# A fused vision-transformer tower: filler matmuls split at each layernorm's mean, second projections placed between first ones, running sums joined last

**Profile.** The page is one execution under the profiler, slowest core; times in us unless marked ns, Lnnn a source line. Parts: engine busy times, 40 slices in busy tenths (PEclk is TensorE's granted clock), DMA queues, the critical chain, the costliest instruction groups (busy, mean ns, idle before and its releaser), DMA issues.

```text
span 192.0 us, 3752 instructions; the slowest of 8 cores (188.5 to 192.0 us)
## 1 busy us (share of the span) xinstructions
PE 180.7 (94%) x1414; PEld 157.9 (82%) x1414; DVE 92.6 (48%) x341; ACT 62.5 (33%) x259; POOL 6.7 (3%) x13
## 2 busy tenths in 40 slices
PE   7799999996999969999999999999799999999994
PEld 4587889885579758879989999998687889899983
DVE  2148647578335867565646475464715522011101
ACT  3012228350111011124654645546001026433220
POOL 3000000000000000000000510000002000000000
PEclk9999999999669999879999999999999999999999
DMA  6899999999999995000159997989300000000000
GB/s 151 248 318 325 334 321 328 339 336 323 346 343 334 294 332 226 0 3 0 43 203 312 315 363 260 296 278 332 150 0 3 0 2 3 0 0 3 0 0 11
DMA packets 6137, 35.89 MB, mean 187 GB/s; under 512 B 676, under 2 KB 1128, under 8 KB 5096
## 3 DMA queue, kind: packets, MB, share of 16 engines
q1 hardware_dynamic: 6120, 35.66, 56.5%
HBM read 35.60 MB, written 0.05 MB: 186 GB/s over the span
## 4 chain that ended last, share of the span: by engine, by line
PE 78%; DVE 12%; DMA 3%; issue 2%; ACT 1%; SPq 0%; DVEq 0%
PE ps L551 22%; PE ps L574 19%; PE ps L561 13%; PE ps L358 9%; DMA p_tok<-p_tok_dram 3%; PE ps L396 2%; PE ps L353 2%; DVE h L1087 2%; PE ps L487 2%; PE ps L513 2%; PE ps L432 1%; PE ps L450 1%; DVE xhat L818 1%; DVE st L822 1%; DVE shared L946 1%
## 5 line engine op out<-in xcount | busy, mean ns | idle before, releaser
L551 PEld LDWEIGHTS ps<-xm,ring 128*128 128x128 f32 x392 | 47.5, 192 | 1.2 <-ACT xm L630 0.7
L551 PE MATMUL ps<-xm,ring 128*128 128x68 f32 x392 | 47.9, 272 | 0.0
L574 PE MATMUL ps<-ring,actT 128*68 128x192 f32 x244 | 44.6, 327 | 1.1 <-DVE actT L1063 0.6
L358 PE MATMUL ps<-filler 128*128 128x256 bf16 x267 | 38.2, 299 | 1.1 <-POOL filler L767 1.1
L574 PEld LDWEIGHTS ps<-ring,actT 128*68 128x68 f32 x244 | 32.7, 140 | 7.5 <-DVE actT L1067 1.1
L358 PEld LDWEIGHTS ps<-filler 128*128 128x128 bf16 x267 | 28.0, 107 | 7.0 <-POOL filler L767 1.1
L561 PE MATMUL ps<-xlow,ring 128*128 128x136 f32 x196 | 29.9, 288 | 0.0
L561 PEld LDWEIGHTS ps<-xlow,ring 128*128 128x128 f32 x196 | 25.1, 191 | 0.0
L711 ACT ACTIVATE gate<-ps,bias_of 128x68 f32<-128x68 f32 x65 | 16.0, 317 | 24.5 <-PE ps L561 24.4
L1087 DVE SCALAR_TENSOR_TENSOR h<-ps,cw,h 68x192 f32<-68x192 f32 x24 | 9.8, 410 | 27.5 <-PE ps L574 27.1
L711 ACT ACTIVATE lin<-ps,bias_of 128x68 f32<-128x68 f32 x65 | 16.2, 337 | 0.0
(11 more groups left out here) (181 smaller groups left out, 155.4 us busy)
## 6 DMA issues: line engine op xcount, KB each, us to landing
ring<-W_dram SPq DMA_DIRECT2D x24, 864.0 KB, 24.3
ring<-W_dram SPq DMA_DIRECT2D x8, 1152.0 KB, 8.1
p_l<-p_l_dram SPq DMA_DIRECT2D x1, 955.0 KB, 9.8
p_l<-p_l_dram SPq DMA_DIRECT2D x1, 905.0 KB, 28.5
shared<-patches_dram SPq DMA_DIRECT2D x2, 390.0 KB, 4.4
p_l<-p_l_dram SPq DMA_DIRECT2D x1, 595.0 KB, 8.4
ring<-W_dram SPq DMA_DIRECT2D x1, 576.0 KB, 21.3
p_m<-p_m_dram SPq DMA_DIRECT2D x1, 572.0 KB, 10.1
```

Source lines behind the costliest of these rows:

```text
L358: pe.matmul(ps[:, bank, 0:256], filler[:, 0:128], filler[:, :], start=True, stop=True)
L551: pe.matmul(hid[:, j * T:(j + 1) * T], w, xm[:, :], start=(j == 0), stop=False)
L574: last = pe.matmul(y_of(L, e), actT[:, U % ACT_BUFS, j * T:(j + 1) * T], wd[j], start=(b == 0), stop=(b == m["down"] - 1))
```

**Old kernel.**

| what | value |
|---|---|
| time, median of 3 runs | 192.67 us (192.25 to 192.8) |
| the profiled execution's own time | 193.81 us |
| span of the profiled (slowest) core | 192.0 us (the eight cores: 188.8, 189.2, 188.5, 189.8, 188.8, 189.0, 190.6, 192.0) |
| mean granted TensorE clock of the cores | 0.991 in cores 0 to 5, 0.982 in core 6, 0.973 in core 7 |
| TensorE busy | 180.7 us, 94% of the span |
| VectorE, ScalarE, GpSimd busy | 92.6, 62.5, 6.7 us |
| first projections on the chain, lines 551 and 561 | 22% and 13% of the span |
| second projections on the chain, line 574 | 19% |
| fillers on the chain, line 358 | 9% |
| TensorE idle ahead of the transposes of the third and of the fifth layernorm | 1.49 us each |

**Reference program.**

```python
tokens = patches @ W.T + b                                 # 16 patches and a class token, D = 192
h = h + attention0(layernorm(h));  h = h + moe0(layernorm(h))   # 16 experts + 1 shared, silu, hidden 128
h = h + trilinear(layernorm(h));   h = h + moe1(layernorm(h))   # 8 experts + 1 shared, silu, hidden 128
h = h + attention2(layernorm(h));  h = h + moe2(layernorm(h))   # 16 experts, swiglu with limits, hidden 384
h = h + convolution3(layernorm(h)); h = h + moe3(layernorm(h))  # 8 experts, relu, hidden 768

def moe(x):        # every expert is computed for every token, cw is 0 where it was not chosen
    for e in experts:
        y[e] = act(x @ W_up[e] + b_up[e]) @ W_down[e]      # silu, swiglu or relu
    return sum(cw[:, e] * y[e]) + cw @ b_down
```

**Modification.** Three parts. First, the single run of fillers at each layernorm becomes two: `BUSY_SUMS[n]` fillers, a wait for the layernorm's mean on VectorE, 12 fillers more, and then the wait for the normalised x as before. The total per layernorm was 28, 19, 20, 24, 20, 22, 21, 27 and becomes 17, 19, 30, 22, 30, 19, 21, 24. Second, in the last two mixtures `up(u)` takes the matmuls of `down(u - 2)` in between its own nine, evenly by count, for u from 2 to the last but one; the steps themselves are unchanged, and so is their number. Third, in the first two mixtures the odd and the even sum stay apart through the last expert, and are joined after it.

```diff
--- before.py
+++ after.py
@@ -87,7 +87,7 @@
 HB = 6 * T
 GMAX = max(m["n"] for m in MOE)
 BUSY, BUSY_SOFT = 6, 12
-BUSY_NORM = (28, 19, 20, 24, 20, 22, 21, 27)
+BUSY_SUMS, BUSY_NORM = (5, 7, 18, 10, 18, 7, 9, 12), 12
 
 
 PACKS = {
@@ -301,8 +301,7 @@
         def added_through(L, e):
 
             before = sum(m["n"] - 1 + m["bias"] + (m["per_unit"] > 1) for m in MOE[:L])
-            return (before + e + 1 + (MOE[L]["bias"] and e > b2_after(L))
-                    + (two_sums(L) and e >= MOE[L]["n"] - 2))
+            return before + e + 1 + (MOE[L]["bias"] and e > b2_after(L))
 
         def biased_through(L, u):
 
@@ -371,7 +370,9 @@
 
             def transpose_x(n, twice=False):
 
-                keep_busy(BUSY_NORM[n], G_BANK)
+                keep_busy(BUSY_SUMS[n], G_BANK)
+                pe.wait_ge(mean_ready, n + 1)
+                keep_busy(BUSY_NORM, G_BANK)
                 pe.wait_ge(ln_ready, n + 1)
                 if n % 2:
                     x = xrms if n == 5 else xhat
@@ -539,47 +540,64 @@
                         last = pe.matmul(o, wr1[:, 1, q * KC:(q + 1) * KC], xlow[:, 0, :], start=False, stop=True)
                     last.then_inc(r_psum, 1)
 
-                def up(u):
+                def down_step(u, k):
+
+                    U = u0 + u
+                    _, _, wd = weights_of(U)
+                    e, b = UNITS_OF[U]["es"][k // m["down"]], k % m["down"]
+                    if k == 0:
+                        pe.wait_ge(act_ready, U + 1)
+                    if b == 0 and e >= len(Y_BANKS):
+
+                        pe.wait_ge(y_added, added_through(L, e - len(Y_BANKS)))
+                    last = pe.matmul(y_of(L, e), actT[:, U % ACT_BUFS, k * T:(k + 1) * T], wd[k],
+                                     start=(b == 0), stop=(b == m["down"] - 1))
+                    if b == m["down"] - 1:
+                        last.then_inc(y_psum, 1)
+
+                def down_steps(u):
+
+                    return len(UNITS_OF[u0 + u]["es"]) * m["down"]
+
+                def down(u):
+                    for k in range(down_steps(u)):
+                        down_step(u, k)
+
+                def up(u, v=None):
+
                     U = u0 + u
                     x, hid = UNITS_OF[U], hidden_psum(U)
                     wu, wl, _ = weights_of(U)
+                    n_up, n_down = len(wu) + len(wl), 0 if v is None else down_steps(v)
                     if U >= H_BANKS:
 
                         pe.wait_ge(act_ready, U - H_BANKS + 1)
                     pe.wait_ge(w_loaded[U], 16)
-                    for j, w in enumerate(wu):
-                        pe.matmul(hid[:, j * T:(j + 1) * T], w, xm[:, :], start=(j == 0), stop=False)
-                    if u == 0:
-                        pe.wait_ge(x1_ready, X1_TAKEN.index(n) + 1)
-                        if L == 3:
-                            router_hidden()
+                    pairs = hid.rearrange("p (a b t) -> p a b t", a=2, b=x["h"])
+                    for i in range(n_up):
+                        j = i - len(wu)
+                        if u == j == 0:
+                            pe.wait_ge(x1_ready, X1_TAKEN.index(n) + 1)
+                            if L == 3:
+                                router_hidden()
+                            else:
+                                gate_logits()
+                        if j < 0:
+                            pe.matmul(hid[:, i * T:(i + 1) * T], wu[i], xm[:, :], start=(i == 0), stop=False)
                         else:
-                            gate_logits()
-                    pairs = hid.rearrange("p (a b t) -> p a b t", a=2, b=x["h"])
-                    for j, w in enumerate(wl):
-
-                        last = pe.matmul(pairs[:, :, j, :], w, xlow[:, :, :], start=False, stop=(j == x["h"] - 1))
-                    last.then_inc(h_psum, 1)
-
-                def down(u):
-                    U = u0 + u
-                    _, _, wd = weights_of(U)
-                    pe.wait_ge(act_ready, U + 1)
-                    for i, e in enumerate(UNITS_OF[U]["es"]):
-                        if e >= len(Y_BANKS):
-
-                            pe.wait_ge(y_added, added_through(L, e - len(Y_BANKS)))
-                        for b in range(m["down"]):
-                            j = i * m["down"] + b
-                            last = pe.matmul(y_of(L, e), actT[:, U % ACT_BUFS, j * T:(j + 1) * T], wd[j],
-                                             start=(b == 0), stop=(b == m["down"] - 1))
-                        last.then_inc(y_psum, 1)
+
+                            last = pe.matmul(pairs[:, :, j, :], wl[j], xlow[:, :, :], start=False, stop=(j == x["h"] - 1))
+                        if i == n_up - 1:
+                            last.then_inc(h_psum, 1)
+                        for k in range(i * n_down // n_up, (i + 1) * n_down // n_up):
+                            down_step(v, k)
 
                 transpose_x(n)
                 pe.wait_ge(x_ready, n + 1)
                 for u in range(units + LAG):
+                    between = m["kind"] != "silu" and LAG <= u < units - 1
                     if u < units:
-                        up(u)
+                        up(u, u - LAG if between else None)
                     if L == 3 and u == 0:
                         gate_logits()
                     if m["bias"] and u == LAG:
@@ -590,7 +608,7 @@
                         pe.wait_ge(cwT_ready, biased + 1)
                         pe.matmul(ps[0:T, G_BANK, 256:256 + D], cwT[0:m["n"], :], V[f"b2_{L}"][0:m["n"], :], start=True,
                                   stop=True).then_inc(b2_psum, 1)
-                    if u >= LAG:
+                    if u >= LAG and not between:
                         down(u - LAG)
 
             tokens()
@@ -1073,7 +1091,7 @@
                         dve.wait_ge(y_psum, m["e0"] + e + 1)
                         c = (cwh if m["kind"] == "swiglu" else cw)[0:T, e:e + 1]
                         last = e == m["n"] - 1
-                        apart = two_sums(L) and e < m["n"] - 2
+                        apart = two_sums(L)
                         if apart and e == 1:
                             ts(h_odd[0:T, :], y_of(L, e), c, None, ALU.mult).then_inc(y_added, 1)
                             continue
@@ -1085,10 +1103,10 @@
                             dve.wait_ge(y_added, added_through(L, e) - 1)
                         to = h_odd if apart and e % 2 else h
                         stt(out=to[0:T, :], in0=y_of(L, e), scalar=c, in1=to[0:T, :], op0=ALU.mult,
-                            op1=ALU.add).then_inc(h_saved if last else y_added, 1)
-                        if two_sums(L) and e == m["n"] - 3:
+                            op1=ALU.add).then_inc(h_saved if last and not apart else y_added, 1)
+                        if last and apart:
                             dve.wait_ge(y_added, added_through(L, e))
-                            tt(h[0:T, :], h[0:T, :], h_odd[0:T, :], ALU.add).then_inc(y_added, 1)
+                            tt(h[0:T, :], h[0:T, :], h_odd[0:T, :], ALU.add).then_inc(h_saved, 1)
                         if m["bias"] and e == b2_after(L):
                             dve.wait_ge(b2_psum, sum(1 for x in MOE[:L + 1] if x["bias"]))
                             dve.wait_ge(y_added, added_through(L, e - two_sums(L)))
```

**Forecast.** TensorE was taken to bound the last two mixtures, and VectorE's chain the layernorms unless fillers outlast it. The terms 2.3 + 0.6 + 1.2 + 0.3 = 4.4 us gave 188.3 us, range 186.3 to 190.9.

**After the run.** Change in run time: -1.4%.

The changed kernel took 190.44 us (median of 4 runs, 189.34 to 191.02) beside 192.64 us for the kernel before: ratio 0.9863, 95% interval 0.9817 to 0.991, so 2.2 us faster, half of the 4.4 us forecast.

The account below looks back on a forecast made before the run.

Parts of the forecast that it names:

- Each second projection behind a 68-column one saves 0.05 us, 46 times, 2.3 us: Third and fourth mixtures: two such places in each of 13 units and four in each of 5, 2.3 us off the path.
- named one as a risk: A mixture's first activations, ready only when wanted, stall TensorE inside a first projection; part of the 193.8 us other side.
- The activations come 2.5 us after their hidden values and are wanted after 3.8, so no new wait: Interleaved mixtures: activations come about 2.5 us after their hidden values, wanted after some 3.8, so TensorE gets no new wait.
- 0.6 us at the first layernorm: First layernorm: x was ready at 11.17 and transposed at 11.80; new fillers remove that 0.6 us.
- 1.2 us for all this: Fillers at the layernorms, with any spared slow clock stretch: 1.2 us counted on the slowest core.
- one hope that mostly failed: Filling the two idle stretches of 1.49 us may also spare a slow stretch of the clock; within the 1.2 us.
- Joining the sums last, 0.15 us each: Joining the sums last drops two dependent steps, about 0.15 us per mixture, 0.3 us in all.

**Why the forecast had the direction and range right, and the gain twice too large.**

**The main cause.** The kernel became 2.2 us faster (192.64 to 190.44 us, ratio 0.9863) by three gains: second projections placed behind first ones of 68 columns (1.8 us on an undisturbed core, 1.1 us of time when done alone, ratio 0.9942), fillers that end with the layernorm (0.54 us at the first one; ratio 0.9923 when done alone), and the sums joined last (0.39 and 0.38 us). Nearly as much again was given back: the interleaving asks for the activations earlier, and where GpSimd's two products of 1.64 us hold VectorE up, TensorE now waits 0.8 to 1.3 us on five of eight cores. With nothing but those products cut into 18 pieces these waits are gone from all cores, and the kernel took 189.71 us where the changed one took 191.74 on the same chip, ratios 0.9766 and 0.9875: the full forecast of 4.4 us is a ratio of 0.977. That the cut takes effect through these waits is shown; that they account for the whole 2.0 us is not (see below). The kernel before with the same cut was not run; in it VectorE is held up too, but TensorE has no such wait to lose on any of its eight cores.

**"Each second projection behind a 68-column one saves 0.05 us, 46 times, 2.3 us": right in mechanism, a little large.** The passes of such a first projection start 0.107 us apart, the time in which 128 columns of weights load, and one with 68 columns loads in about 0.06. Units went from 3.01 to 2.91 us and from 3.98 to 3.78. With the second projections spread only among the first ones of 136 columns, they stayed at 3.01 and 3.99 us. The stages give 0.94 us in the third mixture and 0.9 in the fourth on undisturbed cores, 1.8 for 2.3. In the third mixture the load for the first activations waits 0.2 us, where the forecast had no wait in its sum and named one as a risk; the rest of what is missing there is not accounted for. The Trainium skill, "TensorE: Matmul & The Clock Gate", section "LDWEIGHTS (loading the stationary operand)", puts a load in proportion to the columns of the weights, columns / 1.2 in ns: by it 107 and 57 ns, and the trace agrees with 0.107 and 0.06 us.

**"The activations come 2.5 us after their hidden values and are wanted after 3.8, so no new wait": the step that failed.** The forecast set the delay of the activations against the time until TensorE wants them, and found 1.3 us to spare. Both figures are right for an ordinary unit. But one unit of sixteen is not ordinary: on core 3 GpSimd's products lengthened VectorE's clip (its `lin` operation) from 0.27 to 1.47 us and the next operation from 0.37 to 1.80, so the activations came 2.6 us late, and TensorE waited 1.28 us, what that exceeds the 1.3 us spare by. On core 2 of the same trace only the clip was held up, to 1.41 us, and TensorE did not wait. The kernel before shows the same clip at 1.32 us on its slowest core and no wait of TensorE, because a whole first projection stood between. That was the warning: a VectorE operation of five times its usual length, beside long ones of GpSimd. The Trainium skill, "SBUF — State Buffer", section "Who interferes with whom", says that a VectorE operation with two SBUF inputs, or one in a two-port mode, and a GpSimd operation that reads SBUF exclude each other for the whole of the operation that came first. The trace agrees: the clip ended at 106.01 us, shortly after the first product (1.6 us from 104.25), and with operations of 0.34 us on GpSimd `gated` took 0.46 us.

**Why losing waits of about 1 us gains 2 us of time: shown in part.** The time is that of the slowest of eight cores, and the waits fall unevenly. Over five executions of each on one chip the mean core span was 187.2 us for the changed kernel and 186.1 with the products cut, 1.1 us less; the mean of the slowest core fell from 189.3 to 187.4, 1.9 us. Cores with the same mean clock gained 0.6 to 0.7 us by the cut (186.6 to 185.9 at 0.991, 185.6 to 184.8 at 1.0). The rest came of slow cores: by their mean clocks the changed kernel's cores had 1.3 half-clock stretches each in these executions and those with the cut 1.1, and nothing shows that the cut has a part in that. The start is uneven too: in the changed kernel's trace the first layernorm's mean comes at 8.50 us on the earliest core and at 10.25 on the latest. That last one, core 4, has one half-clock stretch and a wait of 1.1 us and ends at 188.3 us; core 3 has two stretches and a wait of 1.28 us and ends at 188.7; core 5 has neither, and ends at 184.7. Whether a late core meets GpSimd badly more often than another is not settled.

**Fillers, "0.6 us at the first layernorm" and "1.2 us for all this": 1.8 of the 4.4 us in the sum, too much, and one hope that mostly failed.** The 1.2 us were to cover all fillers, and the sum adds the 0.6 us to them a second time. The first layernorm gave 0.54 us. Filling the idle 1.49 us ahead of the third and the fifth layernorm's transposes gave nothing on cores at full clock: the stages behind them take 6.25 and 12.86 us with the old fillers and with the new. That it would spare the slow stretches held for few: every core of the profile before had at least one, and of 80 core spans with the new fillers alone only 9 had none. By the mean clocks (3.4 us at half clock for each 0.009 below 1) there were 1.7 stretches in a core span before and 1.4 with the new fillers. At the same mean clock of 0.991 a core took 189.5 us before and 188.6 with the fillers alone, so the gain there is 0.85 us; as a ratio of times it is 0.9923, 1.5 us, the fewer stretches included.

**Joining the sums last, 0.15 us each: too small by more than half.** It measured 0.39 and 0.38 us, in the stages of the two mixtures; it was not run alone, but with the interleaving alone and with the fillers alone these stages stayed as before (23.10 and 14.42 us). Two adds that had to wait for the one before now start 0.33 us after it instead of 0.43 to 0.5; the forecast took 0.07 us for a dependence where it costs up to 0.17, and these mixtures end on this chain.

**The parts don't add up exactly.** By the ratios 1.1 and 1.5 us alone and 0.77 for the sums make 3.4 us, and the change measured 2.6; the intervals of the ratios, each 0.3 to 0.5% either way, are wide enough to hold that. So the forecast's gain came out twice too large by two terms that were too big (2.3 us for 1.8, and 1.8 for 1.5 or less), one too small (0.3 for 0.77), and the waits that it had ruled out.

**What to carry to other kernels.**

Before moving a consumer closer to its producer, find the longest, not the usual, time of the producer in the whole stage, and look beside it for the other engine that made it long. Behind a first projection with 68 moving columns the weight load was the limit, and a matmul with fewer weight columns placed there is where the interleaving paid; behind 136 moving columns it gave nothing. On eight cores a disturbance that hits some of them can cost the time more than its mean.

**What the runs showed of the hardware beyond that.**

GpSimd operations of 1.64 us stopped VectorE operations for most of their length: 1.47 and 1.80 us for 0.27 and 0.37, while 18 of 0.34 us with more time in all (about 6.2 us against 3.3) made single VectorE operations 0.1 to 0.2 us longer. TensorE's clock fell to half (mean 0.50 in whole microseconds) for 3.4 us, in some cases 6.8, on nearly every core in every kernel. The falls lie almost all in one of the two attentions, at 19 to 28 us and at 76 to 85 us, on some cores in one, on some in both; the few others were at 7 to 15, 49 to 57 and 69 to 74 us. TensorE was busy before them: in the changed kernel it worked 3.96 of the 4 us from 16 to 20 us on core 3, whose clock then was 0.57 from 20 to 24, and 3.95 of them on core 5, whose clock stayed at 1.00. With the products cut, cores with no such stretch (mean clock 1.0) took 184.8 us, cores at 0.991 took 186.0 and cores at 0.982 took 187.4. What decides which core falls stays open.
